# Depthwise convolutions in 32x64 and 32x32 tiles, key parts one by one, and a square root in another place

**Trace summary.** The page is one execution under the profiler, slowest core; times in us unless marked ns, Lnnn a source line. Parts: engine busy times, 40 slices in busy tenths (PEclk is TensorE's granted clock), DMA queues, the critical chain, the costliest instruction groups (busy, mean ns, idle before and its releaser), DMA issues.

```text
span 1307.5 us, 36488 instructions; the slowest of 8 cores (1292.4 to 1307.5 us)
## 1 busy us (share of the span) xinstructions
PE 1144.1 (88%) x16072; PEld 982.4 (75%) x16072; DVE 822.2 (63%) x1355; ACT 432.8 (33%) x837; POOL 458.4 (35%) x420
## 2 busy tenths in 40 slices
PE   0977999999997999999999997599676999999997
PEld 0643888888886888888888885355376999999996
DVE  6825888986992111112333335955558999999996
ACT  1443676765764000001100001000024555555542
POOL 0335474211100600001000001945236777777751
PEclk9985998986997999999999998799897999999998
DMA  9368678887644000000000000000000000000000
GB/s 250 75 163 186 124 146 155 159 145 131 144 83 179 3 3 3 3 3 3 3 3 2 3 3 2 1 1 0 1 1 1 2 1 2 7 1 1 8 1 7
DMA packets 64246, 65.42 MB, mean 50 GB/s; under 512 B 16513, under 2 KB 59985, under 8 KB 63577
## 3 DMA queue, kind: packets, MB, share of 16 engines
q1 hardware_dynamic: 53417, 56.01, 19.3%
q0 software_dynamic: 3536, 4.06, 2.2%
q10 hardware_dynamic: 7136, 3.02, 1.0%
HBM read 56.43 MB, written 10.69 MB: 51 GB/s over the span
## 4 chain that ended last, share of the span: by engine, by line
PE 70%; DVE 9%; DMA 8%; issue 5%; POOL 4%; SPq 2%; DVEq 1%; ACT 1%; POOLq 0%; ACTq 0%
PE ps L1246 25%; PE ps L1364 14%; PE ps L1282 6%; PE ps L1349 6%; PE ps L1184 4%; DVE pad L1573 4%; DMA pad<-values 3%; PE ps L1171 3%; POOL work L666 2%; PE ps L1112 2%; PE ps L1159 2%; DMA qparts<-work 2%; PE ps L1315 2%; PE ps L1213 1%; DMA XG<-in_x 1%
## 5 line engine op out<-in xcount | busy, mean ns | idle before, releaser
L1246 PE MATMUL ps<-pad,w1T 128*64 128x96 f32 x6840 | 327.0, 249 | 34.0 <-DVE pad L1573 33.9
L1246 PEld LDWEIGHTS ps<-pad,w1T 128*64 128x64 f32 x6840 | 291.3, 137 | 68.8 <-DVE pad L1573 67.0
L1364 PE MATMUL ps<-Fwin,pad 128*128 128x176 f32 x1296 | 220.1, 316 | 10.7 <-issue 5.7
L1573 DVE SCALAR_TENSOR_TENSOR pad<-ps,pad 128x96 f32<-128x96 f32 x190 | 48.9, 258 | 285.1 <-PE ps L1246 285.1
L1364 PEld LDWEIGHTS ps<-Fwin,pad 128*128 128x128 f32 x1296 | 196.2, 192 | 12.6 <-issue 7.1
L750 POOL TENSOR_TENSOR pad<-pad 128x768 f32<-128x768 f32 x108 | 160.7, 1489 | 83.9 <-PE ps L1349 64.7
L666 POOL TENSOR_TENSOR work<-pad 128x392 f32<-128x392 f32 (+1 forms) x52 | 72.5, 1423 | 195.3 <-DVE pad L1449 195.3
L1015 ACT ACTIVATE pad<-ps 128x384 f32<-128x384 f32 x216 | 94.3, 488 | 92.8 <-PE ps L1349 92.5
L1349 PE MATMUL ps<-cst,pad 128*128 128x128 f32 x693 | 98.0, 277 | 11.9 <-POOL pad L750 7.4
L782 ACT ACTIVATE tiny<-tiny 128x1 f32<-128x1 f32 x4 | 0.8, 202 | 321.2 <-DVE tiny L1440 321.2
L1514 DVE TENSOR_REDUCE pad<-ps 128x8 f32<-128x968 f32 x72 | 83.6, 1162 | 36.7 <-PE ps L1159 36.3
(11 more groups left out here) (219 smaller groups left out, 1613.4 us busy)
## 6 DMA issues: line engine op xcount, KB each, us to landing
pad<-qparts SPq DMA_DIRECT2D x72, 192.0 KB, 6.4
pad<-values SPq DMA_DIRECT2D x144, 64.3 KB
qparts<-work SPq DMA_DIRECT2D x12, 576.0 KB, 4.3
XG<-in_x SPq DMA_DIRECT2D x4, 1152.0 KB, 12.5
XG<-in_x SPq DMA_DIRECT2D x12, 384.0 KB, 9.4
work<-in_L_conv_feat_s SPq DMA_DIRECT2D x1, 4096.0 KB
work<-kparts SPq DMA_DIRECT2D x36, 96.0 KB, 4.3
pad<-in_qmask POOLq DMA_DIRECT2D x12, 264.0 KB, 5.4
```

The costliest lines, as they stand in the source:

```text
L1246: m = mm(ps[o, bank, 0:W], w1T[:, t, o], rows[:, src, t:t + W], start=False, stop=(t == 8))
L1364: i = mm(ps[:, 3 * (c % 2) + j // 2, 256 * (j % 2):256 * (j % 2) + WINS * CPG], PTS[(2 * c + j // 3) % 4][0:WK, 128 * (j % 3):128 * (j % 3 ...
L1573: V.scalar_tensor_tensor(out=rw, in0=ps[:, bank, 0:W].unsqueeze(1), scalar=0.0, in1=rw, op0=ALU.max, op1=ALU.add).then_inc(S["row_new"], 1)
```

**Timings so far.**

- time, median of 3 runs: 1313.87 us (1309.11 to 1314.81)
- the profiled execution: 1309.59 us; span of its slowest core 1307.5 us
- TensorE busy: 1144.1 us (88%)
- TensorE in the depthwise matmuls (L1112): 68.9 us, 1440 records, first start 31.2 us, last 117.0 us
- VectorE, ScalarE, GpSimd busy: 822.2, 432.8, 458.4 us
- first scores (L1159): 126.88 us

**Reference program.**

```python
qkv = jax.lax.conv_general_dilated(x, qkv_w, window_strides=(1, 1), padding=[(1, 1), (1, 1)],
                                   dimension_numbers=('NCHW', 'OIHW', 'NCHW'), feature_group_count=C)  # 128 -> 384
qkv = qkv + qkv_b[None, :, None, None]
q, k, v = to_heads(qkv[:, 0]), to_heads(qkv[:, 1]), to_heads(qkv[:, 2])      # 8 heads of 16
k_win, v_win = k[:, R, Cc], v[:, R, Cc]                                      # 8x8 dilated window of each query
logits = jnp.einsum('bijnd,bipjqnd->bijnpq', q * scale, k_win)
attn = softmax(logits)
out = jnp.einsum('bijnpq,bipjqnd->bijnd', attn, v_win)
...
scale = gamma / jnp.sqrt(run_var + EPS)       # layer 1: the scale of the scan's convolution
```

**Patch.** Three things change. The depthwise matmuls of a quarter become two sets: for each of the nine taps one 32x64 tile in each group of 32 input channels, then for each of the nine taps one 32x32 tile in each group (in a quarter of queries alone, one wide tile and two narrow ones instead of four narrow ones). GpSimd subtracts both parts of one key quarter before it begins the next, and ScalarE's order puts `kr`, the rounding between them, ahead of that quarter's queries; the rounds of queries, the last query chunk and the first weight transposes move with it. The square root of the scan's variance is taken earlier, and its input is made after the first band of queries instead of the second.

```diff
--- before.py
+++ after.py
@@ -387,13 +387,12 @@
 
 
 
-        L0_ORDER = [("band", 0), ("k", 0), ("v", 0), ("q", 0), ("band", 1), ("kr", 0), ("k", 1), ("v", 1), ("q", 1),
-                    ("kr", 1), ("k", 2), ("v", 2), ("q", 2), ("kr", 2), ("load", 2), ("vt", 0),
-                    ("k", 3), ("v", 3), ("q", 3), ("kr", 3), ("vt", 1), ("round", (0, 0)), ("k", 4), ("v", 4), ("q", 4),
-                    ("band", 2), ("kr", 4), ("vt", 2), ("k", 5), ("v", 5), ("q", 5), ("kr", 5),
-                    ("vt", 3), ("round", (0, 1)), ("root", 0), ("load", 3), ("round", (1, 0)), ("vt", 4), ("q", 6), ("vt", 5),
-                    ("round", (1, 1)), ("job", 0), ("job", 1), ("band", 3), ("q", 7), ("job", 2), ("job", 3), ("job", 4),
-                    ("wofs", 0)]
+        L0_ORDER = [("band", 0), ("k", 0), ("v", 0), ("kr", 0), ("q", 0), ("band", 1), ("k", 1), ("v", 1), ("kr", 1),
+                    ("q", 1), ("k", 2), ("v", 2), ("kr", 2), ("q", 2), ("vt", 0), ("load", 2), ("round", (0, 0)),
+                    ("k", 3), ("v", 3), ("kr", 3), ("q", 3), ("vt", 1), ("root", 0), ("k", 4), ("v", 4), ("kr", 4),
+                    ("q", 4), ("round", (0, 1)), ("band", 2), ("vt", 2), ("k", 5), ("v", 5), ("kr", 5), ("q", 5),
+                    ("vt", 3), ("load", 3), ("round", (1, 0)), ("vt", 4), ("q", 6), ("round", (1, 1)), ("vt", 5),
+                    ("q", 7), ("job", 0), ("job", 1), ("job", 2), ("band", 3), ("job", 3), ("job", 4), ("wofs", 0)]
 
 
         LATE_TAPS = [(3, t, HB * half) for t in range(1, TAPS) for half in range(2)]
@@ -561,19 +560,13 @@
 
 
 
-            for i in range(6 + 1):
-                if i < 6:
-                    g.wait_ge(S["k_ev"], i + 1)
-                    x = kf[i % 2]
-                    nc.gpsimd.tensor_tensor(x, x, kpart[i % 2][0], ALU.subtract).then_inc(S["k_rest"], 1)
-                if i >= 1:
-
-                    g.wait_ge(S["k_round"], i)
-                    p = kpart[(i - 1) % 2]
-                    nc.gpsimd.tensor_tensor(p[2], kf[(i - 1) % 2], p[1], ALU.subtract).then_inc(S["k_split"], 1)
-
-
-            g.drain()
+            def key_parts(i):
+
+                g.wait_ge(S["k_ev"], i + 1)
+                x, p = kf[i % 2], kpart[i % 2]
+                nc.gpsimd.tensor_tensor(x, x, p[0], ALU.subtract).then_inc(S["k_rest"], 1)
+                g.wait_ge(S["k_round"], i + 1)
+                nc.gpsimd.tensor_tensor(p[2], x, p[1], ALU.subtract).then_inc(S["k_split"], 1)
 
             def query_parts(tr):
                 return ([Qsp[tr % 2][:, j].rearrange("p (u a b) -> p u a b", a=8, b=8) for j in range(3)],
@@ -590,12 +583,19 @@
                 g.dma_start(Qst[tr % 2][STACK:KDIM], m.unsqueeze(1).broadcast_to([KR + KC, HEADS, ROWQ])
                             ).then_inc(S[f"qm_in{tr % 2}"], 16)
 
-            for tr in range(2):
-                query_rest(tr, 0)
-                query_rest(tr, 1)
-
-                g.wait_ge(S["kv_ps"], Q_FREE[tr])
-                load_masks(tr)
+            for i in range(4):
+                key_parts(i)
+            query_rest(0, 0)
+            key_parts(4)
+            query_rest(0, 1)
+
+            g.wait_ge(S["kv_ps"], Q_FREE[0])
+            load_masks(0)
+            key_parts(5)
+            query_rest(1, 0)
+            query_rest(1, 1)
+            g.wait_ge(S["kv_ps"], Q_FREE[1])
+            load_masks(1)
 
             def late_tap(k):
                 b, t, lo = LATE_TAPS[k]
@@ -1095,12 +1095,14 @@
                     pe.wait_ge(S["v_ev"], u - 1)
                 if q >= 2:
                     pe.wait_ge(S["qc_ev"], q - 1)
-                for t in range(TAPS):
-                    a, b = t // 3, t % 3
-                    for j in range(3):
-                        for g in range(4):
-                            layer, o = divmod(3 * QUAD * g + QUAD * j, C)
+                wide = ((0, 0), (1, 128), (2, 192), (3, 320))
+                narrow = ((0, 64), (1, 96), (2, 256), (3, 288))
+                for m, tiles in ((2 * QUAD, wide), (QUAD, narrow)):
+                    for t in range(TAPS):
+                        a, b = t // 3, t % 3
+                        for g, o in tiles:
                             lanes = slice(QUAD * g, QUAD * g + QUAD)
+                            layer, at = divmod(o, C)
                             if layer == 0:
                                 r = BAND * Q_BANDS + ROWS * q + a
                                 src, bank = padm[lanes, r:r + ROWS, b:b + W], 2 + q % 2
@@ -1109,13 +1111,13 @@
                                 src, bank = padm[lanes, r:r + 15:2, b:b + 95:2], 2 + 2 * layer + u % 2
                             else:
                                 continue
-                            m = mm(ps[o:o + QUAD, bank, 0:384], qkvT[lanes, t, QUAD * j:QUAD * j + QUAD], src,
+                            c = o - 3 * QUAD * g
+                            i = mm(ps[at:at + m, bank, 0:384], qkvT[lanes, t, c:c + m], src,
                                    start=(t == 0), stop=(t == TAPS - 1))
-                            if t == TAPS - 1:
-                                if (g, j) == (0, 2):
-                                    m.then_inc(S["qc_ps"], 1)
-                                if (g, j) == (3, 2):
-                                    m.then_inc(S["kv_ps"], 1)
+                            if t == TAPS - 1 and o == 96:
+                                i.then_inc(S["qc_ps"], 1)
+                            if t == TAPS - 1 and o == 288:
+                                i.then_inc(S["kv_ps"], 1)
 
             def transpose_early(job):
                 if job == 0:
@@ -1133,9 +1135,9 @@
             transpose_values(4)
             depthwise(None, 6)
             transpose_values(5)
+            depthwise(None, 7)
             transpose_early(0)
             transpose_early(1)
-            depthwise(None, 7)
             for job in range(2, EARLY):
                 transpose_early(job)
 
@@ -1490,10 +1492,10 @@
                         v.drain()
                     i = tap(b, t)
                 i.then_inc(S["q_ready"], 1)
-                if b == 1:
-
+                if b == 0:
                     v.wait_ge(S["w_in"], W_IN)
                     V.tensor_scalar(lv, rvar, EPS, None, ALU.add).then_inc(S["l1c_var"], 1)
+                if b == 1:
                     v.wait_ge(S["l1c_sd"], 1)
                     V.reciprocal(lrs, lsd)
                     v.drain()
```

**Outcome.** Run time went up by 4.4%.

The changed kernel took 1370.17 us, median of 4 runs (1363.25 to 1377.6), against 1311.91 us for the kernel before in the same comparison: a ratio of 1.0445, 95% interval 1.038 to 1.051. It is slower by 58 us. In some executions the cores of one die ran at a lower granted clock and took some per cent longer; the ratios here leave those out, while the median of 1314.29 us further down counts one.

A forecast was written before the change was run, and what follows sets the result against it. TensorE's depthwise convolutions bound the path to the first scores: 31.3 us, six quarters of 23.4 less some 10, two more of 23.4 and 14 of transposes give 222, 95 later; about 10 back, net +85: 1398 us, range 1345 to 1415.

The forecast's parts named there:

- Two sets in a row mean 18 tap times instead of 9: Depthwise loop: nine wide taps then nine narrow ones; at least 11.7 us a full quarter at full clock, against 7.4.
- the forecast bound of 0.65: Depthwise convolutions: taps of one tile follow each other, about 0.65 us a tap at full clock.
- The forecast's 0.82 us a tap for twelve tiles: Kernel before: two full quarters back to back in 14.79 us, read as 0.82 us a tap at clock 1.00.
- Query-only quarters of 23.4 us at half clock: Depthwise, query-only quarters: 18 tap times, 23.4 us each at clock 0.50, against 11.74 before.
- "Mostly the half clock" in the full quarters: Depthwise, six full quarters: narrow phase expected mostly at half clock, 23.4 us a quarter.
- less 10 for the full clock at the start: Depthwise, six full quarters: some 10 us taken off their sum for full clock at the start.
- About 10 us given back by shorter waits for transfers: Delay of the first scores: about 10 us taken back, since the 9.36 us wait for values should shrink.
- Key parts one by one and the earlier root are worth nothing here: Before first scores: convolutions hide the gain from removed key-transfer waits; the root's new place is off this path.
- the second case that it named: Depthwise: if the wide phase lifts the clock, a full quarter costs about 16 us, time near 1355.

**Why the prediction was right on the direction and too high on the size.**

The main cause of the 58 us is the tiling of the depthwise convolutions. With the twelve 32x32 tiles of before put back into the changed kernel it took 1314.29 us, 1.0014 of the kernel before; with the new loop alone put into the kernel before it took 1368.0 us, 1.0449 of it, like the whole change (1.0445). Passes fell from 1440 to 972, but TensorE's time in them rose from 68.9 to 125.7 us, and the first scores moved from 121.3 to 174.9 us in the mean of the cores.

- **Two sets in a row mean 18 tap times instead of 9: right.** A tap time is the time from one tap of a tile to its next; taps of one tile follow each other. Twelve tiles side by side took 6.93 us for a full quarter at full clock; nine wide taps and then nine narrow ones took 12.73 us, 0.71 us a tap against the forecast bound of 0.65. The same two sets made of 32x32 tiles alone took 12.1 us with 216 passes, and the first scores were 42.3 us late in the mean against 53.6, so neither the number of passes nor mainly the shape sets it. The Trainium skill gives the same picture in TensorE: Matmul & The Clock Gate, Measured speedup vs the span model: sixteen tiles at once gain 10.6 times, four 3.07. The trace agrees in kind: at clock 1.00 a tap of twelve tiles took 0.77 us and a tap of four 0.71. The forecast's 0.82 us a tap for twelve tiles "at clock 1.00" was misread: of the 14.79 us it came from, about 3.4 ran at 0.50. No term of its sum rests on that.
- **Query-only quarters of 23.4 us at half clock: right.** Each took 23.44 us at clock 0.50, against 11.74 before. The two, with what stood between them, are 19.7 of the 49.6 us on the slowest core.
- **"Mostly the half clock" in the full quarters: wrong.** This is the step that failed. The forecast took the narrow set for a stretch like the query-only one, because it too has four tiles at a time, and put six quarters at 23.4 us, less 10 for the full clock at the start. It was the other way round: the first six microseconds ran at the lower clock, and all the rest of the six quarters at 1.00. From the first depthwise matmul to the end of the sixth they took 80.3 us, not about 130. So the first scores came at 176.5 us on the slowest core and not near 222. That alone is 45 us too many.

The rows of the kernel before spoke against that reading (windows of the depthwise line, then TensorE's timeline):

```profile
40.00:50.00 10.00, 8.36 (x235) 6.46 (x241) 0.83 0.12 20
...
80.00:89.70 9.70, 2.38 (x76) 1.30 (x53) 0.82 0.63 134
```

```profile
56.94 6.93 PE L1112 MATMUL ps<-pad,w2T 32*32 32x384 f32 x216
...
88.68 1.06 PE L1086 MATMUL ps<-cst,work 128*96 128x128 f32 x4 [3.75 <-ACT work L852]
```

The first row holds the 3.4 us at 0.50 within the 14.79 us. The four tiles at 0.50 had followed 9.7 us in which TensorE was busy for 4 us (2.38 of them in the depthwise line). In that trace the clock fell at about 86.2 us, in the wait of 3.75 us, and the four tiles began at 89.67. So they show what four tiles do when the clock is already low, and not what they do when it is at 1.00. The two stretches differ in one thing more: three of the four query tiles read the same 32 input channels, while a set of a full quarter has one tile in each of the four groups.

- **About 10 us given back by shorter waits for transfers: wrong.** From the first scores to the scan's first matmul the mean of the cores was 278.5 us before and 281.2 after, within the spread of the cores (271 to 284 before, 271 to 291 after). The wait of 9.36 us for values at 161.9 us went, but waits of 6.5 to 9.1 us for query parts and values stand at 225.6, 234.3, 259.5 and 284.2 us in the chain after. After the first scores, TensorE's idle time in the attention that ended with a transfer of query parts or values was 4.7 us before and 8.4 after on the slowest core. This error worked against the one on the clock.
- **Key parts one by one and the earlier root are worth nothing here: right, but not for the reason given.** The forecast said that the longer convolutions would hide the gain. With them the new order added nothing to the time (1.0445 with it, 1.0449 without), but without them it gave nothing either (1.0014, 0.9968 to 1.0061). There no transfer of key parts stands in the chain of waits any more, while before three did, of 2.30, 7.85 and 3.82 us; but TensorE's own program, with the weight transposes behind the last quarter, then ends last, and the first scores come 3.3 us later.

The forecast was 1398 us with a range of 1345 to 1415; the measured 1370 lies in it, nearer to the second case that it named, a time near 1355 if the wide set lifts the clock. That condition came true: under the wide set of the first full quarter the passes went from 838 to 852 ns to about 493 ns. The price did not: the case put a full quarter at 16 us, and it took 12.73, since the narrow set kept the clock at 1.00 too. Its 1355 also takes the 10 us of full clock at the start off twice; its own terms give about 1365. So that this case came near is in part luck: quarters put too long were offset by waits that were not given back and by small terms. By the mean of the cores, 53.6 us of delay at the first scores and 2.7 us in the attention behind them are 56.3 of the 58 us.

**What to carry to other kernels.**

Count the tap times in a row, not the instructions: the taps on one tile follow each other (0.64 us a pass at half clock here), and what small tiles gain is the work that streams beside them. A wider tile that saves instructions but splits the work into sets of unlike shape gives that back: here sets of unlike shape did not overlap, and sets of like shape did at their border. Before a clock read in one stretch is carried to another, look at what the clock was when that stretch began.

**What the runs showed of the hardware.**

- Four tiles at a time, one in each group of 32 input channels, held clock 1.00 in the six full quarters, from 39 to 113 us, while TensorE did not wait. Then it waited 3.46 us between two groups of value transposes, and the clock fell to 0.50 in that wait. The same line, with one wide tile or two narrow ones at a time, then ran at 0.50 for 23.4 us twice over, with TensorE busy throughout. Nor did it rise in the kernel before under four tiles, three of them on the same 32 channels, in 11.74 us. Whether other tiles would have raised it there was not tried.
- A change between 32x64 and 32x32 tiles cost 0.144 us at full clock, and (26.05 - 23.44) / 16 = 0.163 us at half clock in the query-only quarters.
- Two sets of 32x32 tiles overlapped at their border: at clock 0.50 two tiles in each of two sets took 20.70 us for 18 tap times, where one wide tile and then two narrow ones took 23.44. A pass followed the last on its tile every 0.64 us in both; about 2.6 of the 2.7 us are the overlap.
